# Last cross-attention of a gated four-layer model rebuilt in steps of eight heads, with the expert buffers padded in advance

### Which function is being tuned?

```python
# x and ctx: (32, 128, 128) f32; 4 layers, each a gated attention and a gated feed-forward
x = x + tanh(g_xattn[3]) * L3_xattn(layernorm(x), ctx)
x = x + tanh(g_ffn[3]) * L3_ffn(layernorm(x))

def L3_xattn(x, context):            # 16 heads of 64
    xn = layernorm(x) * gamma + beta
    q = xn @ w_q                     # 1024 wide
    k, v = split(context @ w_kv)
    scores = einsum('bqhd,bkhd->bhqk', q * 64 ** -0.5, k)
    attn = softmax(scores)
    out = einsum('bhqk,bkhd->bqhd', attn, v).reshape(B, SQ, 1024)
    return (out @ w_out + b_out) * tanh(gate)

def L3_ffn(x):                       # 16 experts, 4 chosen for each token
    logits = -dist2(x, keys) + x @ rw.T + rb
    topv, topi = top_k(logits, 4); w = softmax(topv)
    out_e = gelu(x @ w1[e].T + b1[e]) @ w2[e].T + b2[e]
    return sum(w_k * out_topi_k)
```

### Which lines change?

A3 is written anew as `heads3` for each engine; A0 keeps its own code. A chunk is eight steps of eight heads (two banks, one for each half of the partitions, "sides"). VectorE takes the negated row maximum of a bank, and nothing is subtracted by it. ScalarE computes each head's exponential straight from the bank, 128x128 an instruction, with the maximum as bias and the row sum as a second output (`accum_out`). VectorE takes the reciprocal of the sums and scales the exponentials. TensorE transposes the scaled ones; the value products have the values (64 wide) as stationary operand and the transposed probabilities as moving one, so that outputs come out transposed, the two sides on the two halves of the partitions, and go to the projection after one copy by VectorE. The transposes of the outputs and the column of ones go.

The regions of the experts (4224 rows of 516 B each, 16 regions) and the unused rows are filled with pad rows in full ahead of the dispatch: six regions after the first context loads of A1, ten after those of A2, all on the SyncE queue that also loads contexts. The pads after the last dispatch go. Results of the four experts of a token are now neighbours in DRAM; the end of F3 issues eight loads, one for each chunk, into buffers of their own, instead of 32 into two buffers, and its loop is unrolled. Routing has the same operations in other places, with bank 7 for bank 5.

```diff
+            def prefill(regions):
+                for e in regions:
+                    sp.dma_start(sent[e * REGION:(e + 1) * REGION, :].rearrange("(n p) d -> p n d", p=P),
+                                 padf3[:, :].unsqueeze(1).to_broadcast([P, REGION // P, ROW3])).then_inc(sem("F3_prefilled"), 16)
...
+                if st == "A1":
+                    sp.dma_start(sent[UNUSED:UNUSED + P, :], padf3[:, :]).then_inc(sem("F3_prefilled"), 16)
+                    prefill(range(PREFILLED_F0))
+                else:
+                    prefill(range(PREFILLED_F0, E3))
                 with sp.Fori(0, NC // 2 - 1) as i:
...
-            with sp.Fori(PADDED_BY_POOL, E3) as e:
-                end = sp.value_load(ends3[0:1, bass.ds(e, 1)], min_val=0, max_val=UNUSED - P)
-                sp.dma_start(sent[bass.ds(end, P), :], padf3[:, :]).then_inc(sem("F3_last_padded"), 16)
-
-            sp.wait_ge(sem("F3_padded"), 16 * (PADDED_BY_POOL + 1))
-            sp.wait_ge(sem("F3_last_padded"), 16 * (E3 - PADDED_BY_POOL))
...
-            def load_outputs(c, p):
-                for k in range(TOP3):
-                    sp.dma_start(combined[:, p, k, :, :], sent_out[bass.ds(c * W + k * TOKENS, W), :].rearrange("(j t) d -> t j d", t=P))\
-                        .then_inc(sem(f"F3_outputs_loaded{p}"), 16)
...
+            for c in range(NC):
+                sp.dma_start(combined[:, c, :, :, :].rearrange("t j k d -> t j (k d)"),
+                             sent_out[c * W * TOP3:(c + 1) * W * TOP3, :].rearrange("(j t k) d -> t j (k d)", t=P, k=TOP3))\
+                    .then_inc(sem(f"F3_outputs_loaded{c}"), 16)
...
-            pl.wait_ge(sem("F3_table"), 1)
-            s_pad = sem("F3_padded")
-            pl.dma_start(sent[UNUSED:UNUSED + P, :], padf3[:, :]).then_inc(s_pad, 16)
-            with pl.Fori(0, PADDED_BY_POOL) as e:
-                end = pl.value_load(ends3[0:1, bass.ds(e, 1)], min_val=0, max_val=UNUSED - P)
-                pl.dma_start(sent[bass.ds(end, P), :], padf3[:, :]).then_inc(s_pad, 16)
...
-                        if unit and not l0:
-                            cc, pp, v = unit
-                            j, qd = divmod(v, QUARTERS)
-                            pe.wait_ge(sem(st + "_pT"), cc * UNITS + (v + 1 + CRED))
-                            pe.wait_ge(sem("A3_normal"), cc * UNITS + (v + 1))
-                            for i in range(HQ):
-                                last = nc.tensor.matmul(bank[4][:, i * (D3 + 1):(i + 1) * (D3 + 1)], pT[:, v % 2, i, :],
-                                                        v3[pp][:, j, head3(qd, i), :], start=True, stop=True)
-                            last.then_inc(sem(st + "_pv_done"), 1)
...
-                                    for q in range(4):
-                                        k = 4 * part_ + q
-                                        last = nc.tensor.transpose(bank[5][:, q * P:q * P + P], on3[:, j % 2, k * P:k * P + P], ident[:, :])
-                                    last.then_inc(sem("A3_oT_full"), 1)
...
+                def scores(c, p, w):
+                    j, half = divmod(w, 2)
+                    reach(pe, "A3_exp", c, 2 * PAIRS, 2 * w)
+                    if w == 0:
+                        pe.wait_ge(sem("A3_slices_ready"), c + 1)
+                    for i in range(HQ):
+                        for side in range(2):
+                            r = slice(D3 * side, D3 * side + D3)
+                            q, k = (qk3[r, p, t + half * HQ + i, j * P:j * P + P] for t in (0, HEADS // 2))
+                            last = nc.tensor.matmul(bank[side][:, i * P:i * P + P], q, k, start=True, stop=True)
+                            if i == HQ - 1:
+                                last.then_inc(sem("A3_scores"), 1)
+
+                def probs_T(c, w):
+
+                    for side in range(2):
+                        pe.wait_ge(sem("A3_normal"), c * (2 * PAIRS) + (2 * w + side + 1))
+                        reach(pe, "A3_pT", c, 2 * PAIRS, 2 * (w - 1) + side + 1)
+                        for i in range(HQ):
+                            last = nc.tensor.transpose(bank[2 + side][:, i * P:i * P + P], ex3_of(w, side)[:, i, :], ident[:, :])
+                        last.then_inc(sem("A3_pT_full"), 1)
+
+                def values(c, p, w):
+
+                    j, half = divmod(w % PAIRS, 2)
+                    pe.wait_ge(sem("A3_pT"), c * (2 * PAIRS) + (2 * w + 2))
+                    reach(pe, "A3_oT", c, PAIRS, w - 1)
+                    for i in range(HQ):
+                        for side in range(2):
+                            last = nc.tensor.matmul(bank[4 + w % 2][D3 * side:D3 * side + D3, i * P:i * P + P], v3[p][:, j, 2 * HQ * half + 2 * i + side, :],
+                                                    pT3(w, side)[:, i, :], start=True, stop=True)
+                    last.then_inc(sem("A3_pv"), 1)
+
+                def project(c, j):
+
+                    if j == 0:
+                        pe.wait_ge(s_xdone, c + (NC * STAGE["A3"] + 1))
+                        reach(pe, "F3_xnT", c, 1, 0)
+                    if j == 2:
+                        reach(pe, "F3_rows_ready", c, 1, 0)
+                    pe.wait_ge(sem("A3_oT"), c * PAIRS + (2 * j + 2))
+                    for k in range(8):
+                        last = nc.tensor.matmul(bank[7][:, j * P:j * P + P], oT3[:, j % 2, k, :], wo3[:, k, :], start=(k == 0), stop=(k == 7))
+                    last.then_inc(sem("A3_y"), 1)
+
+                def body(c, p, more, first=False, live=True):
+
+
+                    for w in range(PAIRS if live else DRAIN3):
+                        mine = slices3_at(w) if more else []
+                        if live:
+                            scores(c, p, w)
+                        if w % 2 == 0 and (live and w >= 4):
+                            project(c, (w - 4) // 2)
+                        if w % 2 == 0 and (not first and w < 4):
+                            project(c - 1, (w - 4) % PAIRS // 2)
+                        for s in mine[:1]:
+                            piece(c + 1, 1 - p, s)
+                        if (live and w >= 1) or (not first and w < 1):
+                            probs_T(c, w - 1)
+                        if (live and w >= 2) or (not first and w < 2):
+                            values(c, p if w >= 2 else 1 - p, w - 2)
+                        for s in mine[1:]:
+                            piece(c + 1, 1 - p, s)
+                        if live and not first and w in (3, 4, 6):
+                            routing(c - 1, {3: 8, 4: 9, 6: 12}[w])
...
+                def exponentials(c, w, side):
+                    act.wait_ge(sem("A3_max"), c * (2 * PAIRS) + (2 * w + side + 1))
+                    reach(act, "A3_pT_full", c, 2 * PAIRS, 2 * (w - 2) + side + 1)
+                    reach(act, "A3_normal", c, 2 * PAIRS, 2 * (w - 2) + side + 1)
+                    for i in range(HQ):
+                        h = 2 * i + side
+                        last = nc.scalar.activation(ex3_of(w, side)[:, i, :], bank[side][:, i * P:i * P + P], ACT.Exp,
+                                                    bias=nm3[:, w % 2, h:h + 1], accum_out=sums3[:, w % 2, h:h + 1])
+                    last.then_inc(sem("A3_exp"), 1)
+
+                def probs_T(c, w, side):
+                    act.wait_ge(sem("A3_pT_full"), c * (2 * PAIRS) + (2 * w + side + 1))
+                    reach(act, "A3_pv", c, PAIRS, w - 1)
+                    copy(pT3(w, side), b4(2 + side)).then_inc(sem("A3_pT"), 1)
+
+                def body(c, p, more, first=False, live=True):
+                    for w in range(PAIRS if live else DRAIN3):
+                        mine = slices3_at(w) if more else []
+                        for side in range(2):
+                            if live:
+                                exponentials(c, w, side)
+                            for s in mine[side:side + 1]:
+                                piece(c + 1, 1 - p, s)
+                        for side in range(2):
+                            if (live and w >= 1) or (not first and w < 1):
+                                probs_T(c, w - 1, side)
+                            for s in mine[2 + side:3 + side]:
+                                piece(c + 1, 1 - p, s)
+                        if live and not first and w in (3, 4, 6):
+                            routing(c - 1, {3: 8, 4: 9, 6: 10}[w])
...
+                def maxima(c, w):
+                    for side in range(2):
+                        dve.wait_ge(sem("A3_scores"), c * (2 * PAIRS) + (2 * w + side + 1))
+                        v.tensor_reduce(nm3[:, w % 2, side:2 * HQ:2], b4(side), AX, ALU.max, negate=True).then_inc(sem("A3_max"), 1)
+
+                def normal(c, w, side):
+
+                    dve.wait_ge(sem("A3_exp"), c * (2 * PAIRS) + (2 * w + side + 1))
+                    step(v.reciprocal(rs3[:, w % 2, side:2 * HQ:2], sums3[:, w % 2, side:2 * HQ:2]))
```

(230 more changed lines are left out.)

340 lines of the change are left out of this document (111 added, 229 removed).

### What did one profiled run look like?

How to read it: one execution, slowest core, us unless ns; L and a number is a source line. 1 busy time by engine, 2 the same in 40 slices (tenths; PEclk the granted TensorE clock), 3 DMA queues, 4 the chain that set the end, 5 groups by cost and what they waited for, 6 DMA issues and landing times.

```text
span 2052.8 us, 36037 instructions
## 1 busy us (share of the span) xinstructions
PE 1475.8 (72%) x9971; PEld 1137.8 (55%) x9972; DVE 1368.4 (67%) x4284; ACT 946.2 (46%) x1980; POOL 493.0 (24%) x512
## 2 busy tenths in 40 slices
PE   4677777877355476676997979769796506999980
PEld 3454555655233353332675757557575406999970
DVE  3888886888799777995564646446465343666647
ACT  3686884323354541002554535445353104777750
POOL 5435222211000010000003031230311343555540
PEclk9998998998655598887998989889898758999995
DMA  6000000001000010000000000000000142222226
GB/s 152 6 11 5 7 6 1 0 0 31 11 0 0 0 33 9 0 0 0 6 6 27 1 28 14 14 27 1 21 9 14 53 186 56 62 68 64 64 69 180
DMA packets 90387, 63.92 MB, mean 31 GB/s; under 512 B 22041, under 2 KB 83501, under 8 KB 89122
## 3 DMA queue, kind: packets, MB, share of 16 engines
q1 hardware_dynamic: 81154, 44.81, 7.9%
q0 software_dynamic: 9120, 17.73, 2.7%
HBM read 42.43 MB, written 21.11 MB: 31 GB/s over the span
## 4 chain that ended last, share of the span: by engine, by line
PE 40%; issue 21%; DVE 21%; another core or an unknown queue 6%; ACT 6%; POOL 3%; DMA 2%; DVEq 1%; SPq 1%; POOLq 0%; ACTq 0%
PE bank L730 6%; PE bank L1138 6%; PE bank L1130 6%; PE bank L794 4%; PE bank L762 3%; PE bank L841 3%; PE bank L771 3%; DVE arena L2035 2%; DVE nm L1553 2%; ACT arena L1161 2%; PE bank L734 2%; DVE att L1554 1%; DMA arena<-expert_outputs 1%; PE bank L827 1%
## 5 line engine op out<-in xcount | busy, mean ns | idle before, releaser
L1161 ACT ACTIVATE arena<-bank 128x512 f32<-128x512 f32 (+6 forms) x440 | 256.7, 611 | 194.6 <-PE bank L994 62.3
L1553 DVE TENSOR_REDUCE nm<-bank 128x4 f32<-128x512 f32 x264 | 180.8, 685 | 192.7 <-PE bank L762 82.1
L516 POOL TENSOR_TENSOR rstd<-ve,mhalf 128x4 f32<-128x4 f32 x64 | 67.0, 1048 | 715.9 <-DVE ve L1534 715.9
L1163 ACT ACTIVATE att<-att 128x512 f32<-128x512 f32 x272 | 171.1, 629 | 92.9 <-DVE att L1554 83.8
L1471 ACT ACTIVATE att<-bank,arena 128x128 f32<-128x128 f32 x576 | 165.0, 372 | 63.0 <-PE bank L1130 56.7
L1554 DVE TENSOR_TENSOR att<-bank,nm 128x512 f32<-128x512 f32 x264 | 182.4, 691 | 9.1
L611 POOL DMA_INDIRECT dispatched_rows<-arena x128 | 125.7, 982 | 255.3 <-DVE arena L1609 212.6
L794 PEld LDWEIGHTS bank<-arena,att 128*128 128x128 f32 x1024 | 139.2, 201 | 80.1 <-issue 78.8
L642 POOL DMA_INDIRECT expert_outputs<-arena x144 | 145.2, 1009 | 147.1 <-issue 95.3
L771 PE MATMUL bank<-ident,att 128*128 128x128 f32 x1024 | 164.8, 284 | 6.4 <-issue 3.9
L1161 ACT ACTIVATE att<-bank 128x512 f32<-128x512 f32 x136 | 81.0, 596 | 189.2 <-PE bank L771 109.8
(11 more groups left out here) (310 smaller groups left out, 3036.2 us busy)
## 6 DMA issues: line engine op xcount, KB each, us to landing
arena<-dispatched_rows SPq DMA_DIRECT2D x144, 64.5 KB
cxT<-in_ctx SPq DMA_DIRECT2D x32, 256.0 KB
arena<-in_L_ffn_w SPq DMA_DIRECT2D x8, 1024.0 KB, 11.8
arena<-expert_outputs SPq DMA_DIRECT2D x32, 256.0 KB, 4.0
expert_outputs<-arena POOLq DMA_INDIRECT x144
dispatched_rows<-arena POOLq DMA_INDIRECT x128
out_x<-x SPq DMA_DIRECT2D x8, 256.0 KB, 5.0
att<-in_L_ffn_b SPq DMA_DIRECT2D x1, 1024.0 KB, 21.4
```

The costliest lines, as they stand in the source:

```text
L1161: copy = lambda o, i: nc.scalar.activation(o, i, ACT.Copy)
L1163: exp = lambda o, i: nc.scalar.activation(o, i, ACT.Exp)
L1553: step(v.tensor_reduce(nm[:, slot, :], src, AX, ALU.max))
```

### What were the times without the change?

| what | value |
|---|---|
| time, median of 3 runs | 2059.96 us (2057.91 to 2061.53) |
| the profiled execution's own time | 2054.41 us |
| its span | 2052.8 us, mean granted clock 0.857 |
| busy: PE, DVE, ACT, POOL | 1475.8, 1368.4, 946.2, 493.0 us |
| residual adds of A3 (L1692), first and last of eight | start at 1065.4 and 1635.8 us |
| stretch 1300:1350 in A3 | PE busy 48.31 us, DVE 32.55, ACT 27.45, granted clock 0.97 |
| stretch 1350:1400 in A3 | PE busy 35.52 us, DVE 22.13, ACT 19.23, granted clock 0.83 |
| waits in 1280:1600, four chunks: ACT att L1161 on an unknown queue | 50.8 us in 4 waits |
| stretch 2000:2053, the final adds | VectorE busy 36.2 us |
| one pad (dispatched_rows<-arena, 64.5 KB), issue to landing | 1.9 us |
| first and last row dispatch (L611) | start at 1102.4 and 1680.3 us |

### What did the forecast say?

TensorE was taken to set the pace in the last attention (48.3 of 50 us busy). From 2060 us, 55 for attention, 21 for pads and 8 for the final combination were subtracted: 1976 us, range 1930 to 2015.

### What happened to the run time?

The edit saved 2.8% of the run time.

The kernel after takes 1999.63 us (median of 8 runs, 1992.9 to 2004.71) against 2056.82 us of before (8 runs): ratio 0.9721, 95% interval 0.9701 to 0.9742, so 57 us less. The profiled execution has a span of 1992.3 us against 2052.8.

What follows compares the result with a forecast made beforehand.

Steps and rivals of the forecast that it cites:

- the ends: After the last attention: pads behind the last dispatch go, 21 us, and the final combination shortens, 8 us.
- The missed term: Last attention: 5.4 to 13.3 us less per chunk, 43 to 106 us in eight, counted as 55 us.
- TensorE's saving: Last attention: output transposes go (5.4 us a chunk), value products take 9.5 to 17.4 us; 5.4 to 13.3 us saved.
- The step that failed: Last attention: VectorE's routing still interrupts the steps, so 55 us were counted out of 43 to 106 us.
- ScalarE: Last attention: 64 small exponentials at about 0.3 us, 19 us for 10 a chunk; below TensorE's work unless beyond 0.5 us each.
- The value products: Last attention: 128 products a chunk, at worst still 0.136 us each, at best 0.074 us if the two sides overlap.
- Pads: After the last dispatch: pads go, so their landing at 1703.45 becomes the dispatch's at 1682.58, 21 us less.
- Final combination: End of kernel: no 5.3 us load wait in each 12.5 us round; adds need about 5 us a chunk; 8 us less.
- The feared fill: Early 34.9 MB fill on the context queue delays second attention's context some 190 us, near 2170 us; slower: chance 0.05.
- The gap at the dispatch: Last attention: some 13 us of each 81.5 us chunk, engines wait while rows are dispatched; expected to stay.

### Why the prediction came close, and where it missed

- **Outcome and main cause.** The time fell by 57 us, from 2056.8 to 1999.6. 35 us of it come from the ends of the expert stage: with the early pads and the new final loads alone, and attention as before, the kernel took 2020.1 us against 2054.9. The rebuilt attention gives only the other 22 us.
- **The missed term: attention.** The prediction forecast 1976 us, 84 us less, of which 55 from the attention; the traces show 25.5 us there. That the total came within 24 us owes something to luck: the ends brought 35 us where 29 were forecast. TensorE's saving itself was real. Eight heads' value products take 1.02 us on the chain, where two units of four heads took 1.7 before, and the output transposes, 0.44 us for every eight heads, are gone. That is 1.1 us a step, some 9 us in the eight steps of a chunk and 70 us in eight chunks (an estimate from these rows), inside the forecast 5.4 to 13.3 us a chunk.
- **The step that failed** is the allowance for what would eat that saving: it named VectorE's routing and nothing else. The runs showed the slices of the next chunk instead, the projections woven in between. They were spread over 15 units of a chunk; the new steps issue three each (the first four), two of them back to back, into one PSUM bank, the buffer that takes TensorE's results. The second of these must wait until ScalarE has copied the first. Between the first and the last residual add TensorE's matmuls stood idle 42 times for 0.69 to 0.77 us for it, 30 us, where before five such waits had 1.2 us. Two adjacent slices took 2.87 us; with two banks they take 1.91 us. With the slices alternating between two banks, the value products on one bank in place of two, and the arithmetic unchanged, the kernel took 1940.9 us, 57 us less than the change. The Trainium skill, "Perfetto Trace Analysis", Matmuls, says that independent groups of matmuls should rotate through PSUM banks, so that one is emptied while the next is computed; these two runs agree, by 57 us. What VectorE's routing costs was not measured.
- **How far the sum closes.** With both costs taken off (two banks, and one wide exponential a side) the kernel took 1924.2 us. Less the 35 us of the ends, the attention is then 96 us faster than before: the 22 us realised, 57 for the banks and 17 for the exponentials. These are differences of the same runs and prove nothing further. 96 us lie inside the 43 to 106 us that the prediction gave TensorE's saving, but above the 70 us read from the chain, so they are not that saving alone. Where the rest comes from stays open.
- **ScalarE.** It was expected at 0.3 us for each exponential and under TensorE's total, thus free. The read of the row sum is an instruction of its own (216 ns in the profile, partly overlapped); four heads take 1.4 to 1.5 us on the chain with their sums, against 0.63 us for one exponential of 128x512. That is some 0.36 us a head, short of the 0.5 us from which the prediction would have counted it, and ScalarE's total stayed below TensorE's (280 against 371 us busy in six chunks). Yet it is not free: one wide exponential for each side, without maximum and sums, gave 21 us. In the trace the copies that TensorE waits for stand behind the exponentials on ScalarE.
- **The value products.** With outputs 64 wide on two halves of the partitions, sixteen records take 1.02 us on the chain against 1.78 us for sixteen of the full-width projection of the same 128 columns in the kernel before, a factor of 1.7. The Trainium skill, "TensorEngine Tiling (Array Packing)", Theoretical Speedup, gives up to 2 for a dimension of at most 64; the trace confirms the direction and stays below that bound.
- **Pads.** The prediction said that 21 us go with the pads behind the last dispatch; from the last residual add to the first expert matmul it was 72.8 us before and 51.9 after, 20.9 us.
- **Final combination.** With all loads issued ahead the prediction expected 8 us less; measured were 12.4. The mechanism was right, one load is waited for. The adds were mis-sized, 4.6 us a chunk instead of 5, which is some 3 of the 4.4 us missed.
- **The feared fill.** The way to a slower kernel priced 34.9 MB at one pad's 34 GB/s and gave 190 us of delay without the working; the whole fill at that rate would be 1026 us. In the run the profile shows 114 to 159 GB/s in the slices that hold the fill, a region of 2128.5 KB landed in a median of 36.4 us, and the start of the last attention came 3.9 us earlier, not 190 later. The rate of a single small transfer was no bound for large ones.
- **The gap at the dispatch**, in which engines wait while rows are scattered to the experts' regions, was expected to stay, and did. With two banks for the slices VectorE still stands idle for 11.1 us and ScalarE for 10.2 us in one chunk while GpSimd issues its scatters. What causes it was not tried.

### What carries over to other kernels?

When work is merged into larger steps, look at what is woven in between: pieces that shared one buffer without harm when spread out will wait for its emptying once they stand together. Count an engine's saving only after asking which single-buffered tile it meets next; here a second bank for the slices, freed by leaving the value products one, was worth as much as the whole change (57 us each). Price a background fill by a long transfer's rate, not by a short one's: here 114 to 159 GB/s against 34.

### What was not expected of the hardware?

A row sum taken with ScalarE's exponential costs a second instruction: 512 of them, 216 ns each in the profile; for 128x128 a pair takes about 0.34 us from start to start, where expert activations of that size without a sum take 0.30 us (three in 0.89 us).

The stretch in which VectorE and ScalarE wait during the row scatters also breaks TensorE's work up into single matmuls. From the timeline of the kernel with two slice banks, 1410:1432 (the releaser in brackets): each matmul group comes after a wait for issue, while GpSimd issues a scatter every 1.26 us.

```profile
1409.80 0.39 PE L839 MATMUL bank<-arena 64*128 64x128 f32 x2 [1.74 <-issue]
...
1411.92 0.61 PE L839 MATMUL bank<-arena 64*128 64x128 f32 x3 [1.74 <-issue]
...
1413.35 0.37 PE L839 MATMUL bank<-arena 64*128 64x128 f32 x1 [0.82 <-issue]
1416.27 0.69 DVE L1791 COPY arena<-bank 128x512 f32<-128x512 f32 x1 [11.12 <-remote]
```
